# Two convolution layers on 8 cores: when GpSimd starts the two row differences of a tile

**Profile.** How to read it: one execution, slowest core, us unless ns; L and a number is a source line. 1 busy time by engine, 2 the same in 40 slices (tenths; PEclk the granted TensorE clock), 3 DMA queues, 4 the chain that set the end, 5 groups by cost and what they waited for, 6 DMA issues and landing times.

```text
span 645.8 us, 7633 instructions; the slowest of 8 cores (635.7 to 645.8 us)
## 1 busy us (share of the span) xinstructions
PE 545.1 (84%) x2722; PEld 253.9 (39%) x2722; DVE 532.0 (82%) x583; ACT 410.4 (64%) x453; POOL 153.5 (24%) x69
## 2 busy tenths in 40 slices
PE   0019989899988999898999999699879788888995
PEld 0004434344433444343444444245434344444443
DVE  3779999899999799999899863678758677776893
ACT  0036677488676596775877784577666666766670
POOL 1036443534435344253634420000000000000000
PEclk9999999899999999999999999699999999999998
DMA  8976999989999989978677768999999999999986
GB/s 232 313 228 164 301 292 283 292 226 290 279 274 273 269 226 287 275 216 212 156 190 195 199 175 215 262 243 328 301 318 311 328 310 312 324 320 323 335 314 207
DMA packets 113131, 171.09 MB, mean 265 GB/s; under 512 B 7373, under 2 KB 73805, under 8 KB 113093
## 3 DMA queue, kind: packets, MB, share of 16 engines
q1 hardware_dynamic: 104160, 137.04, 77.7%
q10 hardware_dynamic: 8933, 33.56, 13.6%
HBM read 77.90 MB, written 67.11 MB: 225 GB/s over the span
## 4 chain that ended last, share of the span: by engine, by line
PE 37%; DMA 26%; DVE 22%; SPq 5%; issue 5%; ACT 3%; DVEq 0%; ACTq 0%
PE acc L410 25%; DMA x<-y 21%; PE acc L418 8%; DVE halves L735 7%; DVE xbn L656 4%; DMA x<-in_xb 3%; DVE yst L748 3%; SPq L290 3%; PE acc L455 2%; SPq L251 2%; ACT halves L569 2%; DMA y<-yst 2%; DVE yst L824 2%; ACT x L574 1%; DVE weights L720 1%
## 5 line engine op out<-in xcount | busy, mean ns | idle before, releaser
L410 PE MATMUL acc<-halves,weights 128*128 128x512 f16 x1152 | 271.4, 386 | 14.9 <-DVE yst L748 7.7
L455 PE MATMUL acc<-x,sign 128*128 128x512 f16 x584 | 177.5, 386 | 27.3 <-ACT x L595 22.5
L410 PEld LDWEIGHTS acc<-halves,weights 128*128 128x128 f16 x1152 | 112.7, 99 | 157.2 <-DVE yst L748 14.7
L807 DVE TENSOR_TENSOR x<-halves,x 128x2048 f16<-128x2048 f32 (+2 forms) x39 | 84.1, 2157 | 51.8 <-ACT x L574 48.0
L735 DVE SCALAR_TENSOR_TENSOR halves<-x,gain,halves 128x1040 f16<-128x1040 f32 x64 | 112.2, 1754 | 16.6 <-ACT halves L499 16.5
L363 POOL TENSOR_TENSOR mixed<-x 128x1040 f32<-128x1040 f32 x32 | 68.0, 2124 | 192.3 <-DVE halves L735 182.5
L569 ACT ACTIVATE halves<-x,shift_n,gain_y 128x2048 f32<-128x2048 f32 (+1 forms) x35 | 72.4, 2068 | 58.2 <-DMA x<-y 58.1
L516 ACT ACTIVATE square_buf<-yst,unlevel 128x1024 f16<-128x1024 f32 x64 | 72.8, 1138 | 49.8 <-DVE yst L748 49.8
L418 PE MATMUL acc<-sides,weights 128*128 128x512 f16 x384 | 98.8, 380 | 1.0 <-DMA sides<-halves 0.9
L656 DVE BATCH_NORM_STATS2 xbn<-x 128x6 f32<-128x508 f32 (+1 forms) x128 | 80.0, 666 | 16.2 <-DMA x<-in_xb 15.8
L363 POOL TENSOR_TENSOR x<-x 128x1040 f32<-128x1040 f32 x32 | 85.1, 2661 | 28.7 <-DVE mv L666 26.0
(11 more groups left out here) (81 smaller groups left out, 339.3 us busy)
## 6 DMA issues: line engine op xcount, KB each, us to landing
x<-y SPq DMA_DIRECT2D x73, 512.0 KB, 23.8
y<-yst SPq DMA_DIRECT2D x32, 1024.0 KB, 6.5
x<-in_xb SPq DMA_DIRECT2D x56, 520.0 KB, 6.7
sides<-halves SPq DMA_DIRECT2D x192, 130.0 KB, 4.4
y<-yst ACTq DMA_DIRECT2D x26, 896.0 KB, 12.0
y<-mixed ACTq DMA_DIRECT2D x9, 896.0 KB, 11.7
x<-in_xb SPq DMA_DIRECT2D x8, 585.0 KB, 7.1
bandf<-in_band SPq DMA_DIRECT2D x8, 384.0 KB, 6.0
```

What stands on the lines that cost most here:

```text
L410: nc.tensor.matmul(sums(part)[:, a:a + 4, :], wt[k % 2][:, w:w + P], part_rows(src[r])[:, a:a + 4, j:j + J_OUT], start=(j == 0 and wt is w ...
L455: mm = nc.tensor.matmul(out, wt, src[:, c0 + tap - 1:c1 + tap - 1, 1:1 + J_OUT], start=first, stop=last)
L807: nc.vector.tensor_tensor(dst[:, ws, 1, cs, 1:1 + J_OUT], src, dst[:, ws, 0, cs, 1:1 + J_OUT], ALU.subtract).then_inc(ready, 1)
```

**Old kernel.**

| | before |
|---|---|
| time, median of 3 runs | 645.06 us |
| the profiled execution's own time, and its span on core 6 | 647.56 us, 645.8 us |
| busy over the span: TensorE, VectorE, ScalarE, GpSimd | 545.1, 532.0, 410.4, 153.5 us |
| low half from `x` (MID, UP), L735 | 64, mean 1754 ns |
| low half from `mixed` (DOWN), L735 | 32, mean 1313 ns |
| difference DOWN on GpSimd, L363 | 32, mean 2124 ns |
| difference UP on GpSimd, L363 | 32, mean 2661 ns |
| high part from `x` on ScalarE, L499 | 64, mean 1156 ns |
| `finish_rows` on VectorE, L748 | 64, mean 1272 ns |
| GpSimd idle before L363 until a low half on VectorE ended | 182.5 us |

**Task.**

```python
# x: (8, 8, 1024, 1024) float32
x = x + conv13x13_depthwise(reflect_pad(_gn(x), 6), w0)                  # layer 0
x = x + conv3x3(edge_pad(_gn(x), 1), binarize(w1)) + bias                # layer 1

def _gn(v, G=4, eps=1e-5):          # group norm: 4 groups of 2 channels
    g = v.reshape(B_, G, C_ // G, H_, W_)
    m = jnp.mean(g, axis=(2, 3, 4), keepdims=True)
    s = jnp.var(g, axis=(2, 3, 4), keepdims=True)
    return ((g - m) / jnp.sqrt(s + eps)).reshape(v.shape)
```

**Patch.**

`lo_ready` counts the low halves done; `PARTS` is 3, `DOWN` is 1. DOWN of tile n waited for the low half DOWN of tile n-2, the last reader of its buffer; it now waits for the low half MID of tile n-1. UP of tile n waited for DOWN of tile n alone; it now also waits for the low half UP of tile n-1.

```diff
                     for i in range(2 * t, min(2 * t + 3, PIECES)):
                         pool.wait_ge(*piece_of(k, i))
-                    after(pool, lo_ready, PARTS * (n - 2) + DOWN + 1)
+                    after(pool, lo_ready, PARTS * (n - 1) + 1)
                 else:
 
                     pool.wait_ge(mixed_ready, 2 * n + 1)
+                    after(pool, lo_ready, PARTS * n)
                 nc.gpsimd.tensor_tensor(part_source(n, part), x_rows(n, 2 if part == DOWN else 0), x_rows(n, 1),
                                         ALU.subtract).then_inc(mixed_ready, 1)
```

**Predicted.** VectorE and TensorE bound the kernel in turn; 20 us added less 10 removed, less slack, left 6 us a group, 18 in three groups, plus about 1 at the start: 664 us, range 645 to 676.

**After the run.** Run time went up by 6.8%.

| | before | after |
|---|---|---|
| time, median | 645.06 us | 689.25 us (687.49 to 691.18) |
| ratio to before, 95% interval | | 1.0683 (1.0662 to 1.0705) |
| span of the profiled core | 645.8 us | 687.3 us |
| VectorE busy over the span | 532.0 us | 498.4 us |
| VectorE idle over the span (span minus busy) | 113.8 us | 188.9 us |

The kernel became 6.8% slower. VectorE has 33.6 us less to do and stands still 75.1 us longer; the difference, 41.5 us, is that of the two spans. Nearly all of it lies in layer 0, which ends 39.6 us later on the mean of the cores. Layer 1 is the same program in both kernels; it took 2.0 us longer on the mean of the cores and 3.6 us longer on the two profiled ones (240.3 against 236.7 us).

The account below looks back on a forecast made before the run.

Parts of the forecast that it names:

- added: UP's new wait for the previous tile's low half UP: VectorE waits 2.1 or 3.3 us a tile, 20 us a group.
- What is removed: Collisions of the differences with low halves and weight preparation: 0.9 us a tile, some 3 a group, about 10 a group.
- what the slack absorbs: In a group of eight tiles, VectorE's 4 us of slack absorb part of the net 10 us, leaving 6.
- the last group: The last group of tiles has no statistics and absorbs the net loss.
- the start: The start adds about 1 us to the kernel.
- The way to no loss: VectorE's new waits fall on time waiting for TensorE anyway; only removed collisions count, kernel ends near 640 us.

**Why the prediction was wrong.**

The direction was right and the size was not: 664 us was forecast, with 676 us as the upper bound, and 689.25 us was measured. The main cause of the measured time is the one the prediction named as "added": the new wait makes GpSimd's difference UP start only when VectorE has ended the low half UP of the tile before, and the next low half (the float16 remainder that VectorE computes of each part), MID, needs that difference, then the centring and the high part on ScalarE. This closes a ring of waits from VectorE back to VectorE. With only this wait in place the kernel took 677.4 us against 644.9, with the later release of DOWN added 689.25, and with UP's wait set one low half earlier and all else as in the changed kernel 641.9.

- **What is removed: nearly right.** The forecast was that VectorE gains about 10 us in a group of eight tiles from the collisions that go away. Its busy time fell by 8.4, 9.0 and 8.5 us in the first three groups and 7.9 in the last seven tile steps, in all from 532.0 to 498.4 us. The low halves from `x` went from a mean of 1754 to 1303 ns, and the addition that mixes the weights from 2054 to 770 ns. Less was gained than forecast, since the differences now fall in part on other work: the low half from `mixed` went from 1313 to 1508 ns, and the update of `bandf`, a step of the weights' preparation, over 160 columns from 377 to 1205 ns. One reading behind this term was off: in the tile that the prediction took its row from, it is DOWN, not UP, that holds up the low half UP. DOWN ended at 185.92 us; the low half, which had started at 184.84, ended 1.09 us after that, close to its undisturbed 1.29; and UP, which started while that low half ran, took 2.91 us instead of 2.02. The Trainium skill's page "SBUF — State Buffer", in the section "SBUF: two separate sides" under "Reading the diagram", says that the pair of ports which VectorE and GpSimd share is an exclusive lock held for a whole instruction, and that a VectorE instruction with two SBUF inputs takes part in it against a GpSimd instruction that reads SBUF. The traces agree, by the times just given. `finish_rows`, with one input from PSUM, and the statistics, with one input, kept their lengths (1272 and 1274 ns, 666 and 669 ns).
- **What is added: right in kind, a little small.** VectorE was to wait 2.1 us in a tile with statistics and 3.3 us in one without, 20 us a group. In single tiles 2.2 and 3.4 us were measured. In the tiles without statistics a second low half, UP, also waits for its high part, up to 2.5 us, which the forecast did not have. Over a group the waits of the low halves from `x` came to 22.7, 22.4 and 20.9 us.
- **The step that failed: what the slack absorbs.** The prediction took 4 us a group off for idle time that VectorE already had, leaving 6 of 10 us, and held that the last group absorbs its share wholly: 18 us, and 1 for the start. But 3.0 of the 3.6 us of that idle time, in the stretch from 212 to 247 us of the kernel before, were already a wait of the low half MID for its high part:

```profile
218.69 2.35 DVE L735 SCALAR_TENSOR_TENSOR halves<-x,gain,halves 128x1040 f16<-128x1040 f32 x1 [3.04 <-ACT halves L499]
```

The same low half waits 3.4 us in the changed kernel, for the new chain. No other idle time was there to be used up: VectorE's whole idle time rose by 19.7, 19.3 and 19.6 us a group, against 16 forecast (20 less 4), and with the smaller gain the groups became 11.3, 10.4 and 11.0 us longer instead of 6. The last group was to lose nothing. Its last seven tile steps became 12.6 us longer; 5.4 us of that came back by the end of layer 0, so it lost 7.2. On the two profiled cores the account is 32.7 us for three groups, 7.2 for the last, 2.0 less at the start and 3.6 more in layer 1: 41.5 us, the difference of the spans.
- **Why so little was absorbed.** With statistics, one turn of the ring holds 4.5 us on GpSimd and ScalarE, in which VectorE has only 2.2 us of other work ready, and then 7.4 us on VectorE, which had no pause in these tiles before: 11.9 us in all in a tile of that kind. Without statistics the ring runs over ScalarE: the prediction took its `centre` and one high part into the chain but not the other five operations that stand between them and the low half UP in program order. That turn takes 11.36 us, where TensorE needs 10.4 for a tile. With the two squares taken out of that order these tiles took 10.40 us, the last seven steps 4.4 us less and the kernel 681.3 us, 7.9 us less. And with UP made 0.93 us shorter, 27.4 us came back of the 28.7 that 31 turns could give: nearly every turn passes its length on to the kernel.
- **The way to no loss did not come about.** The prediction's strongest argument against itself held that the new waits fall on time in which VectorE would wait for TensorE anyway, and that the time ends near 640 us. VectorE's idle time rose by 75.1 us in all, nearly as much as its waits for the high part did (79.0 us, from 16.6 to 95.6). Nor does the lower granted clock of TensorE (0.963 against 0.984) carry the loss: TensorE holds 8% of the chain that ended last, where it held 37%, and the shorter UP, which is no work of TensorE, brought 27.4 us back, against 8.3 us for the same cut in the kernel before.

What stays open: moving DOWN alone cost 15.5 us and UP's wait alone 32.5 us, together 48.0 against the 44.2 us of the whole change. For the first part the two traces show a low half DOWN that goes from 1313 to 2116 ns because UP runs in front of it, and with UP held back until that low half had ended the loss was gone; how the 15.5 us come about is not shown, as VectorE was only 2.5 us busier in all. The 8.2 us of the last seven steps that do not go with ScalarE's squares were not taken apart, and neither were the 3.6 us of layer 1.

**What to carry to other kernels.**

Before a wait is added that makes one engine start behind another's step, follow the chain from that start until it comes back to the same engine, through the program order of every engine on the way, and count everything on it, not only the operations that carry the data. If it closes, a tile takes at least one turn. Before slack is set against such a wait, look at what the idle time is: here 3.0 of the 3.6 us counted as slack were a wait for the very operation that the new chain delays, and the 4 us a group taken off were not there. Where a collision is to be avoided, try the release one step earlier as well: here that step was worth 47 us against the changed kernel. Against the kernel before it gained 0.5%.

**What the runs showed of the hardware.**

- Where GpSimd and VectorE collided in the rows read here, the instruction that started second was lengthened. UP, started while a low half ran, took 2.91 us against 2.02. With DOWN moved alone, a low half DOWN that began 0.50 us after UP took 2.62 us against 1.29, and UP kept its 2.03; one that began 0.03 us after UP took 3.10. The low half of 2.62 us ended 1.09 us after UP's end, nearly the whole of its undisturbed length: it was held back until GpSimd had ended rather than slowed in proportion.
- Shorter VectorE operations with two SBUF inputs lost the most for their size: the mixing addition in float16 took a mean of 558 ns with only UP's wait in place and a median of 2265 ns in the kernel before; a `bandf` update of 160 columns a mean of 376 ns with only UP's wait and 1205 ns in the changed kernel.
- VectorE had no pause from 156 to 212 us of the kernel before, and taking 33.6 us of work off it left the kernel 44 us slower, as its inputs came later: its waits for the high part grew by 79.0 us.
